# Four post-norm layers on eight cores: PSUM banks and step order of the two many-headed attentions

### What does this kernel compute?

```python
# layer 1: 16 heads of 16 features, causal
q, k = _rope(q, cos, sin), _rope(k, cos, sin)
scores = jnp.einsum('bhqd,bhkd->bhqk', q, k) / math.sqrt(D)
scores = jnp.where(causal, scores, -jnp.inf)
attn = jax.nn.softmax(scores, axis=-1)
op = jnp.einsum('bhqk,bhkd->bhqd', attn, v)
return op.transpose(0, 2, 1, 3).reshape(B, S, E) @ Wo

# layer 3: 32 query heads and 8 key heads of 8 features, no mask
k, v = jnp.repeat(k, group, axis=2), jnp.repeat(v, group, axis=2)
scores = jnp.einsum('bqhd,bkhd->bhqk', q, k) * scale
out = jnp.einsum('bhqk,bkhd->bqhd', jax.nn.softmax(scores, axis=-1), v)
return out.reshape(b, s, HIDDEN) @ wo.T
```

### What was edited?

In the causal attention, turns of keys and unstacks move to bank 3. Bank 3 comes free because the scores of the first 128 queries of every pair now share bank 2, and those of the other 128 alternate between banks 0 and 1; the second tile is computed first, and the first tile waits for a new semaphore that VectorE raises when the pair before has been read. Unstack and divide of the causal attention each come one slot later (5 and 6 become 6 and 7). In the last attention, turns of keys and queries move from a group's first slot to its third, and unstack and divide come earlier (7 and 9 become 5 and 6). The first four turns of the causal attention use banks 3, 7, 4, 5 in place of 7, 4, 5, 7.

```diff
-    UNSTACK, DIVIDE = (5, 6) if PER_GROUP == 2 else (7, 9)
+    UNSTACK, DIVIDE, TURNS_AT = (6, 7, 0) if causal else (5, 6, PER_GROUP // 2)
...
-        if at == 0 and 0 < g < GROUPS - 1:
+        if at == TURNS_AT and 0 < g < GROUPS - 1:
             schedule += turns_of(g + 1)
...
-    early_banks = [(pT, None), (pST[:, 0], 0), (pST[:, 1], 1)]
...
+    def place(step, k, n):
+        early_turn = step == "turn" and n < sum(len(turns_of(g)) for g in range(AHEAD))
+        if early_turn:
+            number = early_home_numbers[n % len(early_home_numbers)]
+        else:
+            number = home_numbers[k[0] if step == "turn" else "unstack"]
+        waits = left.get(number)
...
+    early_home_numbers = [3, 7, 4, 5] if causal else [7, 4, 5]
+    home_numbers = {"max": 7, "q": 7, "k": 3 if causal else 7, "unstack": 3 if causal else 7}
     for step, k in schedule:
         if step == "turn":
...
+            number, waits = place(step, k, turn_count[k] - 1)
+            bank_of[k], waits_of[k] = bank(number), waits
+            left[number] = [(turn_copied, turn_count[k])] + ([(k_copied, k_order.index(k) + 1)] if k[0] == "k" else [])
         elif step == "unstack":
...
+            number, waits = place(step, k, None)
+            bank_of[k], waits_of[k] = bank(number), waits
+            left[number] = [(o_ready, k + 1)]
...
-    def of_tile(banks, t):
+    def of_tile(p, t):
...
+        if causal:
+            scores = bank(2)[:, 0:TOK] if t == 0 else bank(p % 2)
+        else:
+            scores = pS[p % 2][:, t]
+        return scores.rearrange("p (j q) -> p j q", j=2)
...
         def scores(p):
...
-            for t, (_, start, end) in enumerate(spans):
-                last = pe.matmul(of_tile(pS[p % 2], t), qT[:, s, b, t * P:(t + 1) * P], two_alone(s, kb, first)[:, :, start:end],
+            for t, (_, start, end) in reversed(list(enumerate(spans))):
+                if causal and t == 0 and p > 0:
+                    pe.wait_ge(first_tile_read, p)
+                last = pe.matmul(of_tile(p, t), qT[:, s, b, t * P:(t + 1) * P], two_alone(s, kb, first)[:, :, start:end],
                                  start=True, stop=not causal, skip_group_check=True)
-            if causal:
-                for t in range(TILES):
-                    last = add_mask(of_tile(pS[p % 2], t)[:, :, t * P:(t + 1) * P], consts["mask_qk"])
+                if causal:
+                    last = add_mask(of_tile(p, t)[:, :, t * P:(t + 1) * P], consts["mask_qk"])
...
         def maxima(p):
...
                 for t in range(TILES):
-                    last = dve.tensor_reduce(to[:, t], of_tile(pS[p % 2], t), AX.X, ALU.max, negate=True)
-                last.then_inc(max_ready, 1)
+                    dve.tensor_reduce(to[:, t], of_tile(p, t), AX.X, ALU.max, negate=True).then_inc((first_tile_read, max_ready)[t], 1)
...
-            from_heads(order, a3, f3, ("values", 15), ("values", 15), ("divide", 6))
+            from_heads(order, a3, f3, ("values", 15), ("values", 15), ("unstack", 7))
```

More of the change, by code:

```diff
@@ L1220, in heads_stage @@
     TURN_OUT, OUT = (pS[0][:, 0], pV), (pS[0][:, 1], pT)
-    set_up = m_.sem("set_up")
+    set_up, first_tile_read = m_.sem("set_up"), m_.sem("first_tile_read")
     sides_ready, v_ready, v_copied = m_.sem("sides_ready"), m_.sem("v_ready"), m_.sem("v_copied")
@@ L1233, in heads_stage @@
     sides_bank = [pST[:, 0], pST[:, 1], pV, pV]
-    early_banks = [(pT, None), (pST[:, 0], 0), (pST[:, 1], 1)]
-    turn_bank, turn_before = {}, {}
-    last_user = {}
-    unstack_before, ends = {}, {}
+    bank_of, waits_of, left = {}, {}, {}
+    def place(step, k, n):
[5 more added lines that the diff above has]
+        waits = left.get(number)
+        if waits is None:
+            waits = {4: [(turned_parts, 2)], 5: [(turned_parts, 4)]}.get(number, [handed_over[3]] if number == 3 and 3 in handed_over else [])
+        return number, waits
+    early_home_numbers = [3, 7, 4, 5] if causal else [7, 4, 5]
+    home_numbers = {"max": 7, "q": 7, "k": 3 if causal else 7, "unstack": 3 if causal else 7}
     for step, k in schedule:
         if step == "turn":
[L1240 to L1245, removed]
-        elif step == "unstack":
[L1247 to L1254, removed]
+            number, waits = place(step, k, turn_count[k] - 1)
+            bank_of[k], waits_of[k] = bank(number), waits
+            left[number] = [(turn_copied, turn_count[k])] + ([(k_copied, k_order.index(k) + 1)] if k[0] == "k" else [])
+        elif step == "unstack":
+            number, waits = place(step, k, None)
+            bank_of[k], waits_of[k] = bank(number), waits
+            left[number] = [(o_ready, k + 1)]
     def by_tile(bank):
@@ L1262, in halves @@
         return bank.rearrange("p (a q) -> p a q", a=2)
-    def of_tile(banks, t):
-        keys = spans[t][2] - spans[t][1]
-        return banks[:, t, 0:2 * keys].rearrange("p (j q) -> p j q", j=2)
+    def of_tile(p, t):
[4 more added lines that the diff above has]
+        return scores.rearrange("p (j q) -> p j q", j=2)
     def slots_of(pad, s, t):
@@ L1322, in turn @@
             which, s, i = k
[L1323 to L1326, removed]
+            for taken in waits_of[k]:
+                pe.wait_ge(*taken)
             if which == "max":
@@ L1333, in turn @@
             pad = f32(k_pad if which == "k" else q_pad)
-            bank = by_tile(turn_bank[k])
+            bank = by_tile(bank_of[k])
             for b in range(2):
@@ L1354, in scores @@
             if p < 2:
-                for taken in (2 * p, 2 * p + 1):
+                for taken in (0, 1, 2) if causal else (2 * p, 2 * p + 1):
                     if taken in handed_over:
@@ L1411, in unstack @@
         def unstack(n):
-            pe.wait_ge(*unstack_before[n])
-            pe.wait_ge(k_copied, n_k_before[n])
+            for taken in waits_of[n]:
+                pe.wait_ge(*taken)
             pe.wait_ge(quads_copied, n + 1)
-            bank = by_tile(pT)
+            bank = by_tile(bank_of[n])
             for half in range(2):
@@ L1475, in turn @@
             if which != "k":
-                nc.scalar.copy(qT[:, s, 2 * i:2 * i + 2].rearrange("p b q -> p (b q)"), turn_bank[k]).then_inc(turn_copied, 1)
+                nc.scalar.copy(qT[:, s, 2 * i:2 * i + 2].rearrange("p b q -> p (b q)"), bank_of[k]).then_inc(turn_copied, 1)
                 return
@@ L1482, in turn @@
             for j in range(0, PER_BLOCK, 2):
-                last = nc.scalar.copy(own_rows(s, i, j), halves(turn_bank[k])[SLOT * j:SLOT * (j + 1)])
+                last = nc.scalar.copy(own_rows(s, i, j), halves(bank_of[k])[SLOT * j:SLOT * (j + 1)])
             last.then_inc(turn_copied, 1)
@@ L1549, in turn @@
             for j in range(1, PER_BLOCK, 2):
-                last = dve.tensor_copy(own_rows(s, i, j), halves(turn_bank[k])[SLOT * j:SLOT * (j + 1)])
+                last = dve.tensor_copy(own_rows(s, i, j), halves(bank_of[k])[SLOT * j:SLOT * (j + 1)])
             last.then_inc(k_copied, 1)
@@ L1581, in divide @@
             dve.wait_ge(unstacked, n + 1)
-            quads = pT.rearrange("p (a h e) -> p a h e", a=4, e=QUAD)
+            quads = bank_of[n].rearrange("p (a h e) -> p a h e", a=4, e=QUAD)
             dve.reciprocal(inv_sum[:, n % 2], quads[:, :, :, dims]).then_inc(inverted, 1)
@@ L1637, in gpsimd @@
         return {"set_pads": set_pads, "clear": clear_others, "sides": sum_rotated, "out": measure, "beside": besides}
-    leaves = {0: (oT_lo, 1), 1: (norm.z_ready, first_n + 1), 2: (max_ready, PAIRS), 3: (max_ready, PAIRS), 4: (probs_ready, PAIRS),
-              5: (probs_ready, PAIRS), 6: (oT_lo, 2), 7: (norm.z_ready, first_n + 2)}
+    leaves = {0: (oT_lo, 1), 1: (norm.z_ready, first_n + 1), 2: (max_ready, PAIRS), 3: (o_ready, OUTPUTS) if causal else (max_ready, PAIRS),
+              4: (probs_ready, PAIRS), 5: (probs_ready, PAIRS), 6: (oT_lo, 2), 7: (norm.z_ready, first_n + 2)}
     return Stage(schedule, sync, tensor, scalar, vector, gpsimd, leaves)
```

### What does the profiler show before the change?

How to read it: one execution, slowest core, us unless ns; L and a number is a source line. 1 busy time by engine, 2 the same in 40 slices (tenths; PEclk the granted TensorE clock), 3 DMA queues, 4 the chain that set the end, 5 groups by cost and what they waited for, 6 DMA issues and landing times. The chain is left out here.

```text
span 640.1 us, 9386 instructions; the slowest of 8 cores (636.4 to 640.1 us)
## 1 busy us (share of the span) xinstructions
PE 491.7 (77%) x3418; PEld 415.0 (65%) x3418; DVE 443.7 (69%) x783; ACT 297.9 (47%) x535; POOL 176.4 (28%) x167
## 2 busy tenths in 40 slices
PE   3779999886999765566788739896678578888793
PEld 2679998885799644444567737775677454544693
DVE  3778899986578867565737838999746785664453
ACT  3555565563377444666847621000033256667431
POOL 0222133955023615213411127455001310000001
PEclk9999999997999957787879967899788698999998
DMA  8498410000011200212002110010000100200000
GB/s 230 137 264 172 113 50 2 13 14 25 1 36 59 79 12 17 75 49 67 26 13 63 50 50 1 25 51 25 1 22 22 51 1 25 75 1 1 0 2 34
DMA packets 12429, 31.24 MB, mean 49 GB/s; under 512 B 2400, under 2 KB 4832, under 8 KB 12000
## 3 DMA queue, kind: packets, MB, share of 16 engines
q1 hardware_dynamic: 10560, 25.27, 14.4%
q0 software_dynamic: 1536, 4.72, 2.1%
q10 hardware_dynamic: 288, 0.66, 0.4%
HBM read 27.75 MB, written 2.88 MB: 48 GB/s over the span
## 5 line engine op out<-in xcount | busy, mean ns | idle before, releaser
L567 POOL TENSOR_SCALAR all_lut_bit<-all_lut_buffers 128x384 uint8<-128x384 bf16 (+1 forms) x36 | 44.5, 1235 | 119.5 <-DVE all_lut_buffers L546 86.1
L524 ACT ACTIVATE all_lut_buffers<-all_lut_low_bit,all_lut,all_lut_steps 128x384 f32<-128x384 bf16 x96 | 66.3, 704 | 10.2 <-DVE all_lut_buffers L546 10.1
L546 DVE COPY_PREDICATED all_lut_buffers<-all_lut_bit,all_lut_buffers 128x384 f32<-128x384 uint8 x84 | 65.0, 775 | 2.7 <-ACT all_lut_buffers L524 1.4
L692 POOL TENSOR_TENSOR all_rstd<-all_mean_var,all_eps 128x2 f32<-128x2 f32 x16 | 3.3, 206 | 214.8 <-DVE all_mean_var L682 214.6
L1492 ACT ACTIVATE a_probs<-banks 128x1024 f32<-128x1024 f32 (+1 forms) x48 | 45.9, 956 | 24.7 <-PE banks L1379 14.3
L1576 DVE TENSOR_REDUCE a_q_pad<-banks 128x4 f32<-128x1024 f32 x32 | 38.5, 1222 | 18.8 <-PE banks L1361 18.5
L832 PE MATMUL banks<-all_xT,f_act 128*128 128x256 f32 x280 | 45.1, 293 | 3.4 <-DVE all_xT L742 3.4
L1337 PE MATMUL banks<-all_ident,a_q_pad 128*128 128x128 f32 x128 | 24.3, 325 | 28.5 <-ACT a_kT L1483 14.7
L832 PE MATMUL banks<-all_xT,f_mul 128*128 128x256 f32 x280 | 43.3, 286 | 0.0
L832 PEld LDWEIGHTS banks<-all_xT,f_act 128*128 128x128 f32 x280 | 38.3, 195 | 4.7 <-DVE all_xT L742 4.4
L1337 PEld LDWEIGHTS banks<-all_ident,a_q_pad 128*128 128x128 f32 x128 | 17.5, 165 | 34.6 <-ACT a_kT L1483 16.4
(11 more groups left out here) (230 smaller groups left out, 1282.6 us busy)
## 6 DMA issues: line engine op xcount, KB each, us to landing
all_shared<-in_a_q SPq DMA_DIRECT2D x4, 512.0 KB, 9.9
a__26112_54<-in_a_out SPq DMA_DIRECT2D x3, 512.0 KB, 13.8
all_shared<-in_f_act SPq DMA_DIRECT2D x1, 1024.0 KB, 7.1
all_shared<-in_f_mul SPq DMA_DIRECT2D x1, 1024.0 KB, 10.2
all_shared<-in_f_down SPq DMA_DIRECT2D x1, 1024.0 KB, 12.7
a__26112_54<-in_f_act SPq DMA_DIRECT2D x2, 512.0 KB, 7.6
a__26112_54<-in_f_mul SPq DMA_DIRECT2D x2, 512.0 KB, 8.1
a__26112_54<-in_f_down SPq DMA_DIRECT2D x2, 512.0 KB, 5.9
```

Of the source, the lines that this page charges most:

```text
L524: self.nc.scalar.activation(self.leaf(c, v), self.low_bit[:, c % 2], ACT.Identity, scale=self.steps[:, v:v + 1], bias=self.lut[:, 2 * v:2 ...
L546: dve.copy_predicated(to, self.bit[:, c % 2, 3 - bit], of).then_inc(self.merged, 1)
L567: pool.tensor_scalar(to, of, self.THRESHOLDS[k], None, ALU.is_ge).then_inc(self.compared, 1)
```

### How fast was the old version?

| what | value |
|---|---|
| time, median of 3 runs | 644.77 us (643.43 to 645.09) |
| the profiled execution: own time, span | 641.95 us, 640.1 us |
| busy over the span | PE 491.7 us (77%), DVE 443.7 us (69%), ACT 297.9 us (47%) |
| 260 to 320 us, within the causal attention | PE 39.6 us busy, DVE 39.7, ACT 42.4 |
| 535 to 595 us, within the last attention | PE 52.3 us busy, DVE 33.2, ACT 37.7 |
| causal maxima, L1573 | 32 reductions, 16.3 us busy |

### What happened to the run time?

Faster: a run takes 4.4% less time than it did.

The kernel after takes 615.37 us (613.9 to 618.45, 4 runs) against 644.15 us before in 4 runs: a ratio of 0.9559, 95% interval 0.9518 to 0.9599. Times are medians of all runs of a kernel; one run each with the keys put back (658.18 us) and with the stacked values put back (635.74 us) fell in a slower state of the chip, and the ratios leave these two out.

What follows compares the result with a forecast made beforehand. The prediction held that the order of turns and unstacks through bank 7, not arithmetic, holds up TensorE in the causal attention. It summed 644.8 - 7 (causal) - 2.5 (last attention) = 635.3 us, range 628.5 to 642 us.

Steps and rivals of the forecast that it cites:

- Turns of queries wait for key copies, and a second bank removes that: Causal attention, bank 7: TensorE's turns waited 12.0 us for key copies between 250 and 320 us; keys in bank 3 end this.
- The causal stage gives 7 us, half of a ceiling of 14.4 us, which were ScalarE's waits for TensorE: Causal attention: up to 15.0 us of TensorE's waits removed, gain capped by ScalarE's 14.4 us, about half expected, 7 us.
- the halving: Causal attention: about half of 14.4 us expected, as in-order ScalarE, weight-buffer waits and TensorE's one-pair lead remain.
- Unstacks of the causal attention no longer wait for copies of queries, 3.0 us: Causal attention: unstacks waited 3.0 us for a copy of turned queries; now they come a slot after the last turn.
- The first tile's single bank could cost 14 us if VectorE is always late: Causal first-tile scores: VectorE about 1 us late in all 14 slots gives about 649 us; held unlikely, chance of slower 0.08.
- The last attention gives 2.5 us, as turns no longer wait for divisions: Last attention: waits of 2.5 us for divisions and 1.3 us of unstacks, 3.8 us at most; 2.5 us taken.

### Why the prediction missed the size

**The main cause.** The kernel is faster because the causal attention's turns of keys have a bank of their own. With only the keys put back into the queries' bank, and all else as after, the kernel took 639.55 us in place of 615.37, about 24 of the 28.8 us, and the causal maxima 78.2 to 78.7 us in place of 57. Before, a queries' turn had to wait until both ScalarE and VectorE had copied the keys' turn out of the bank. This is one group before:

```profile
264.63 0.66 PE L1337 MATMUL banks<-all_ident,a_k_pad 128*128 128x128 f32 x4 [1.01 <-ACT a_qT L1476]
...
265.49 2.29 DVE L546 COPY_PREDICATED all_lut_buffers<-all_lut_bit,all_lut_buffers 128x384 f32<-128x384 uint8 x4
...
267.81 0.69 DVE L1550 CAST a_kT<-banks 64x512 fp32r<-64x512 f32 x1
267.85 0.69 ACT L524 ACTIVATE all_lut_buffers<-all_lut_low_bit,all_lut,all_lut_steps 128x384 f32<-128x384 bf16 x1
268.45 0.56 ACT L1483 CAST a_kT<-banks 64x512 fp32r<-64x512 f32 x1
...
269.06 1.11 PE L1337 MATMUL banks<-all_ident,a_q_pad 128*128 128x128 f32 x4 [3.78 <-ACT a_kT L1483]
```

These are the same two turns after:

```profile
255.39 1.06 PE L1348 MATMUL banks<-all_ident,a_k_pad 128*128 128x128 f32 x4
...
256.24 1.08 PE L1348 MATMUL banks<-all_ident,a_q_pad 128*128 128x128 f32 x4
...
258.24 0.69 DVE L1563 CAST a_kT<-banks 64x512 fp32r<-64x512 f32 x1
...
259.05 0.57 ACT L1496 CAST a_kT<-banks 64x512 fp32r<-64x512 f32 x1
```

The copies are hardly sooner done after the keys' turn than before (4.2 us in place of 4.4), but nothing waits for them until the next group's scores. It was a loop: TensorE waited for copies, the copies stood behind look-up work, and the engines that owed the copies then waited for scores and turns that TensorE could not give yet. VectorE's waits for the causal scores fell from 22.5 to 2.6 us, before and after:

```profile
DVE a_q_pad L1573 <- PE banks L1342: 22.5, 11, 4.7
```

```profile
DVE a_q_pad L1586 <- PE banks L1353: 2.6, 4, 1.2
```

Point by point:

- *Turns of queries wait for key copies, and a second bank removes that:* right, and it is the main cause.
- *The causal stage gives 7 us, half of a ceiling of 14.4 us, which were ScalarE's waits for TensorE:* this is the step that failed. The stage gave 22.7 us, three times the term and more than its ceiling, and the term had three faults. The waits were read from 250 us on, although the stage's turns run from 230 us; over the whole stretch ScalarE's waits for TensorE's turns and transposed scores were 14.8 + 7.2 = 22.0 us. TensorE's row "issue" was not counted, though it stood for waits for key copies too: with it those were 21.9 us in the whole stretch and 15.8 from 250 us on. And the halving had no row behind it: ScalarE's idle time fell by 22.8 us, not by 7, and its waits for VectorE's look-up fell too, from 5.3 to 2.0 us. That 21.9 and 22.7 lie so close is in part luck: TensorE's idle time fell by 16.2 us only, as new waits came, 5.7 us of them for the first tile, and the other 5.8 us are busy time at a higher clock.
- *Unstacks of the causal attention no longer wait for copies of queries, 3.0 us:* the wait went, but with the stacked values put back into the shared bank and their steps one slot earlier the kernel took 617.2 us, the same as after within the noise.
- *The first tile's single bank could cost 14 us if VectorE is always late:* it was late four times, for 5.7 us in all. That it would mostly not be late was right; the cost is paid out of the larger gain.
- *The last attention gives 2.5 us, as turns no longer wait for divisions:* those waits went and 2.0 us are gained among its pairs, but 1.9 us are lost behind them. With its order put back the kernel took 616.02 us against 615.37, and the two intervals overlap.
- *Not foreseen:* about 4 us that need neither the keys' bank nor the last attention's order: with the keys put back the kernel was still 0.7% faster than before (0.9912 to 0.9956), and on core 7 the stretch from the attention before the last one to the last one's output is 147 us before, and 143 us after, with the keys put back and with the last attention's order put back alike. Some 2.3 us of it can be seen at the last attention's start. Before, each turn waited for VectorE's copies of all earlier keys, in whatever bank; after, for its own bank's last user alone. This is that start before and after:

```profile
505.02 1.08 PE L1337 MATMUL banks<-all_ident,a_k_pad 128*128 128x128 f32 x4
...
506.60 1.39 DVE L1550 CAST a_kT<-banks 32x512 fp32r<-32x512 f32 x2
508.10 1.94 PE L1337 MATMUL banks<-all_ident,a_q_pad 128*128 128x128 f32 x8 [2.00 <-issue]
```

```profile
478.96 1.09 PE L1348 MATMUL banks<-all_ident,a_k_pad 128*128 128x128 f32 x4
...
479.84 1.92 PE L1348 MATMUL banks<-all_ident,a_q_pad 128*128 128x128 f32 x8
```

The queries' turns there go into banks 4 and 5, which no copy of keys held. The causal attention's first turns show the same, with waits of 0.90 and 0.83 us before (part of the 21.9 us) and none after: from the first turn of keys to the first maxima it is 7.1 us before, 4.7 after and 4.4 with only the keys put back. No run put the old rule back alone, so that it makes these gains is read from the traces and not shown by a run. Where another 1.5 us among the last attention's pairs come from was not tried.

- *The clock was left out of the sum:* TensorE's busy time in the causal stretch fell by 5.8 us at a higher granted clock (0.86 in place of 0.77), a quarter of what the stage gave. It came with the shorter idle times and was not tried apart from them.

The Trainium skill, "Perfetto Trace Analysis", section "Optimization Strategy" under "Identifying Performance Opportunities", says that a gap which keeps returning can mean that SBUF or PSUM has no room for the next tile. This case agrees: five gaps of 3.2 to 4.4 us in front of queries' turns went when the keys got another bank. The Trainium skill's "PSUM — Partial Sum Buffer", section "Engine vs sequencer instructions", calls the queues of ScalarE and VectorE strictly first in, first out. The trace agrees: in the kernel before, VectorE's key copy at 242.53 us ran behind three look-up operations though its data had been there since 239 us. In the causal maxima the second bank was worth 13.6 us with the look-up work taken out of the causal attention and 22.1 us with it.

### What carries over to other kernels?

When two transposes share a PSUM bank and busy engines copy them out, start the price of a second bank from the whole of the waits on that line over the whole stage, rows without a named releaser included, and take off only what a row supports, such as waits that the new placing brings. Ask who waits in turn for the engine that waits: here TensorE, ScalarE and VectorE waited for one another in a ring, and all three got idle time back at once. Give the bank first to the tile whose copies stand longest behind other work; here keys gave 24 us and stacked values nothing measurable. Let a wait name its own bank's last user, not a count of all copies; the traces show 2.0 us of such a wait gone at one stage's start.

### What did the runs show of the hardware?

TensorE's granted clock moved with its idle time: over about 340 matmuls of the causal stretch it was 0.77 with the keys in the queries' bank and 0.86 with a bank of their own (core 7), where busy time fell from 55.3 to 49.5 us. With the look-up taken out of this attention it was 0.87 and 0.97, where busy time fell from 45.9 to 39.3 us. The same happened the other way at the end of the last attention: the kernel after has 0.72 there, and the kernel with the last attention's order put back 1.00. The 1.76 us by which the output's turn starts earlier in the kernel after end as 0.5 us at the last output matmul (575.1 against 575.6 us). Just ahead of that turn TensorE had sat idle for 2.74 us, as the last unstack had moved ahead of this gap; with the order put back the unstack stands in the gap, and 2.31 us are left. That the longer gap brought the clock down is not shown apart from the order.
